# Order of the row transposes and the q products in an attention and feed-forward kernel

## The chip, the cores and the metric

The kernel runs on one core of a Trainium2 chip. The metric is the device time of one execution in microseconds (us). PE is TensorE, DVE VectorE, ACT ScalarE, POOL GpSimd; SP issues most DMAs.

## The reference

Two blocks follow each other on x of 2 x 2048 rows of 512. The first is cross attention: the rows are normalised, multiplied by w_q, and attend in 16 heads of 32 to 128 context rows per batch; the result goes through w_proj, is scaled by tanh of a gate and added to x. The second is a feed-forward block with weights that are stored as integers with scales.

```python
    x = x + jnp.tanh(g_xattn[0]) * _L0_xattn_ref(_layernorm(x, axis=-1), ctx_1024, mask_BxS2_ik0, ...)
    x = x + jnp.tanh(g_ffn[0]) * _L0_ffn_ref(_layernorm(x, axis=-1), ...)
...
        q = (xn @ w_q).reshape(B, N1, HEADS, HEAD_DIM).transpose(0, 2, 1, 3)
        attn = jnp.einsum('bhqd,bhkd->bhqk', q, k) * SCALE
        attn = jax.nn.softmax(attn, axis=-1)
        out = jnp.einsum('bhqk,bhkd->bhqd', attn, v)
        return out @ w_proj + b_proj
```

## The kernel before, in words

The rows are cut into 8 chunks of 512 (CHUNK). Attention is done in 32 units: unit v is chunk v // 4 and a group of four heads, m = v % 4, which is one block of 128 columns of q. Each product is split for accuracy into a high and a low part, so that a block of the sum costs three matmuls (`split_product`, lines 238 to 240). The feed-forward block (`feed_forward`) runs afterwards and is not changed.

Attention is a pipeline that is written out by hand: each engine has a function `step(i, k)` that does its work for several units at once, and semaphores tie the engines together. Step k (here always counted as one number, 8 i + k) runs from -8 to 37. Steps 8 to 23 are a loop, the others are unrolled. In step k PE does, in this order (`step`, from line 656):

- `scores_for_max(k + 1)`, L581: four matmuls of q_hi with the keys into two banks ps_max, in two pairs; DVE takes a maximum from each (`take_max`, L885), and a bank is free again when it has.
- `queries(k + 2)`, L238 to L240 into ps_qm: 12 matmuls in two halves of 6. The first half stands between the two pairs of L581, the second behind the second pair. ACT then writes q_hi (L762), DVE writes q_lo from ps_qm and q_hi (L892), and SP stores both to DRAM and loads them back in another layout (q_pack) for the scores.
- `turn_x(k + 6)`, L634 into ps_xp: 4 transposes of normalised rows (AHEAD is 6). They wait for the rows (norm_ready), for ACT to have copied the block before (xt_f_ready), and for DVE to have taken the projection of tile k - 6 out of ps_xp (x1_ready, `add_residual`, L930). ACT copies the block twice (`take_x`, xt_hi L784 and xt_f L787), POOL makes xt_lo (L1177).
- `weighted_values(k - 1)`, L619 and L623, which wait for the low parts of the probabilities, p_lo: two from DVE (L922), two from POOL (L1189).
- `turn_maxima(k + 1)`, L589; ACT copies the result to max_row (L794).
- the scores of unit k, L604, four matmuls into two banks ps_s, with the projection of tile k - 5 (`project`, L238 to L240 into ps_xp) between them. ACT takes two exponentials from each (`probabilities`, p_f L773 and p_hi L775), and L604 of the third waits for p_hi of the first.

ps_xp is one bank; the transposes and the projection share it. From step 5 on the projection uses it. DVE's order in a step is: maxima of the first pair, L930, maxima of the second pair, half of the row work, q_lo, the other half of the row work, the sums' inverse (L901 to L906), p_lo of two heads, o_f (L914). The row work is that of the layer normalisation, and it is not the same in each step: four L938 in steps with k % 4 == 3 (two ahead of q_lo and two behind it), two L955 behind q_lo in steps with k % 4 == 0, one on each side of q_lo in steps with k % 4 == 1, none in the others. POOL turns the statistics into scales (L1199 to L1211) in the steps with k % 4 == 3, ahead of its p_lo.

Ahead of step -1 PE also computes the values (L728), and in step -1 ACT takes the maxima ahead of everything else. In step 0 the exponentials wait for setup_over, which DVE gives behind q_lo (`value_rest`).

Of the kernel before, what the change touches and what calls it, by code (L numbers as in the profile page):

```python
# [48 lines left out]
def after(eng, semaphore, count):  # L49

    if not isinstance(count, int) or count > 0:
        eng.wait_ge(semaphore, count)
# [191 lines left out]
def attention(nc, env):  # L244
# [16 lines left out]
    B, D, KB, FB, TT, KEYS, NCHUNK, SCALE = (g(n) for n in ("B", "D", "KB", "FB", "TT", "KEYS", "NCHUNK", "SCALE"))  # L261
# [9 lines left out]
    UNITS = NCHUNK * KB  # L271
    PER = 2 * KB
    LOOPS = UNITS // PER
    AHEAD = KB + 2
# [3 lines left out]
    with ExitStack() as scope:  # L278
# [87 lines left out]
        def real(i, k, n):  # L366

            return not isinstance(i, int) or 0 <= PER * i + k < n
# [31 lines left out]
        def normal_rows(i, c):  # L400

            return x_rows(c) if real(i, KB * c, UNITS) else x_norm
# [156 lines left out]
        def _(pe):  # L559
            def queries(i, k, blocks):  # L560

                v, c, m = PER * i + k, (k // KB) % 2, k % KB
                if 0 in blocks:
                    after(pe, xt_hi_ready, KB * (2 * i + k // KB + 1))
                    after(pe, xt_lo_ready, KB * (2 * i + k // KB + 1))
                    after(pe, q_lo_ready, v)
                block = slice(m * P, (m + 1) * P)
                last = split_product(nc, ps_qm[:, :], [(wq_hi[:, n, block], wq_lo[:, n, block]) for n in range(KB)],
                                     [(xt_hi[c][:, n, :], xt_lo[c][:, n, :]) for n in range(KB)], blocks)
                if KB - 1 in blocks:  # L570
                    last.then_inc(q_done, 1)

            def scores_for_max(i, k, tiles):

                v, b, m = PER * i + k, (k // KB) % 2, k % KB
                after(pe, q_hi_ready, v + 1)
                for t in tiles:
                    after(pe, max_taken, TT * v + t - 1)
                    if t == 1:
                        after(pe, max_row_ready, v)  # L580
                    nc.tensor.matmul(ps_max[t % 2][:, :], q_hi[k % 2][:, t * P:(t + 1) * P],  # L581
                                     k_hi[:, m, b, :, :].rearrange("p j n -> p (j n)"),
                                     start=True, stop=True).then_inc(max_done, 1)

            def turn_maxima(i, k):
                v = PER * i + k
                after(pe, max_taken, TT * (v + 1))
                for t in range(TT):
                    last = nc.tensor.transpose(ps_max[1][0:HG, t * P:(t + 1) * P], maxima[k % 2][:, t, :], ident[:, :])  # L589
                last.then_inc(max_turned, 1)  # L590
# [16 lines left out]
            def weighted_values(i, k):  # L607


                v, b, m = PER * i + k, (k // KB) % 2, k % KB  # L610
                after(pe, p_hi_ready, HG * (v + 1))
                after(pe, p_lo_dve, lo_counts(i, k)[0])
                after(pe, p_lo_pool, lo_counts(i, k)[1])
                after(pe, o_f_ready, v)
                terms = [(v_parts[0], p_hi), (v_parts[1], p_hi), (v_parts[0], p_lo)]
                for n, (part, probs) in enumerate(terms):
                    for j in range(HG):
                        h = HG * m + j
                        nc.tensor.matmul(ps_o[HEAD * j:HEAD * (j + 1), :], part[:, b, h * HEAD:(h + 1) * HEAD], probs[j][:, :],  # L619
                                         start=(n == 0), stop=(n == len(terms) - 1))  # L620
                for n, probs in enumerate((p_hi, p_lo)):
                    for j in range(HG):
                        last = nc.tensor.matmul(ps_den[HEAD * j:HEAD * (j + 1), :], scale16[:, :], probs[j][:, :],  # L623
                                                start=(n == 0), stop=(n == 1))
                last.then_inc(pv_done, 1)

            def turn_x(i, k):

                job, n = PER * i + k, k % KB
                after(pe, norm_ready, TT * (2 * i + k // KB + 1))  # L630
                after(pe, xt_f_ready, job)
                after(pe, x1_ready, job - AHEAD - 5)
                for t in range(TT):
                    last = nc.tensor.transpose(ps_xp[:, t * P:(t + 1) * P], normal_rows(i, k // KB)[:, t, n * P:(n + 1) * P],  # L634
                                               ident[:, :])
                last.then_inc(xt_turned, 1)
# [19 lines left out]
            def step(i, k):  # L656


                first, second = range(KB // 2), range(KB // 2, KB)
                if real(i, k + 1, UNITS):  # L660
                    scores_for_max(i, k + 1, (0, 1))
                if real(i, k + 2, UNITS):
                    queries(i, k + 2, first)
                if real(i, k + 1, UNITS):
                    scores_for_max(i, k + 1, (2, 3))
                if real(i, k + 2, UNITS):
                    queries(i, k + 2, second)
                if real(i, k + AHEAD, UNITS + KB):
                    turn_x(i, k + AHEAD)
                if real(i, k - 1, UNITS):  # L670
                    weighted_values(i, k - 1)
                if real(i, k + 1, UNITS):
                    turn_maxima(i, k + 1)
                if real(i, k, UNITS):
                    scores(i, k, 0)
                    scores(i, k, 1)
                if real(i, k - 5, UNITS) and not real(i, k - 5 + KB, UNITS):
                    if k % 2:
                        for blocks in (first, second):
                            project(i, k - 5, blocks)  # L680
                            project(i, k - 4, blocks)
                    return
                if real(i, k - 5, UNITS):
                    project(i, k - 5, first)
                if real(i, k, UNITS):
                    scores(i, k, 2)
                if real(i, k - 5, UNITS):
                    project(i, k - 5, second)
                if real(i, k, UNITS):
                    scores(i, k, 3)  # L690
# [66 lines left out]
        def _(act):  # L757
# [19 lines left out]
            def take_x(i, k):  # L777
                job, n = PER * i + k, k % KB
                gain, shift, hi = (gx_c, bx_c, xt_hi) if real(i, k, UNITS) else (h_gain, h_shift, ht_hi)
                if not real(i, k, UNITS):  # L780
                    act.wait_ge(scales_ready, 1)
                after(act, xt_turned, job + 1)
                after(act, q_done, KB * (2 * i + k // KB - 1))
                nc.scalar.activation(hi[k // KB % 2][:, n, :], ps_xp[:, :], ACT.Identity, bias=shift[:, n:n + 1],  # L784
                                     scale=gain[:, n:n + 1]).then_inc(xt_hi_ready, 1)
                after(act, xt_lo_ready, job - 1)
                nc.scalar.activation(xt_f[n % 2][:, :], ps_xp[:, :], ACT.Identity, bias=shift[:, n:n + 1],  # L787
                                     scale=gain[:, n:n + 1]).then_inc(xt_f_ready, 1)

            def take_maxima(i, k):  # L790
                v = PER * i + k
                after(act, max_turned, v + 1)
                after(act, max_packed[k % 2], 16 * HG * before_in_slot(i, k))
                nc.scalar.copy(max_row[k % 2][:, :], ps_max[1][0:HG, :]).then_inc(max_row_ready, 1)  # L794
# [8 lines left out]
            def step(i, k):  # L803
                first_maxima = isinstance(i, int) and PER * i + k == -1
                if first_maxima:
                    take_maxima(i, k + 1)
                if real(i, k + 2, UNITS):
                    take_queries(i, k + 2)
                if real(i, k + AHEAD, UNITS + KB):
                    take_x(i, k + AHEAD)  # L810
                if real(i, k + 1, UNITS) and not first_maxima:
                    take_maxima(i, k + 1)
                if real(i, k, UNITS):
                    for j in range(HG):
                        probabilities(i, k, j)
                if real(i, k - 1, UNITS):
                    outputs_hi(i, k - 1)
                if isinstance(i, int):
                    last_steps(PER * i + k)
# [808 lines left out]
```

## Time and profile before

| | |
|---|---|
| runs | 1099.59 us median of 3 (1096.32 to 1099.66) |
| the profiled execution | 1091.72 us, its span 1089.9 us |
| PE | 1030.1 us busy, 95% of the span |
| DVE | 648.7 us, 60% |
| ACT | 398.8 us, 37% |
| POOL | 329.1 us, 30% |
| attention | up to about 400 us of the span |

The profile is one execution. Times count from the start of its span. A busy time of PE includes the modelled end of each matmul, so that matmuls which follow each other overlap in it: the distance between two starts tells how long one takes. In brackets behind an instruction stands how long its engine was idle before it, and which instruction released it. "x4" means that four alike were merged.

### The profile page before, as it was taken

The page shows a single profiled execution, that of the slowest core. Times are in us where ns is not written, and L with a number is a line of the kernel's source. Part 1 is how long each engine was busy: PE and PEld are TensorE (multiplying, and loading weights), DVE is VectorE, ACT ScalarE, POOL GpSimd, SP SyncE. Part 2 cuts the span into 40 slices and gives each one's busy share as a digit, 9 for nine tenths or more (in the row PEclk, how much of TensorE's full clock was granted, in tenths as well). Part 3 has the DMA queues.
Part 4 walks back from the last instruction along what each step waited for, and adds up shares of the span by engine and source line. Part 5 has one row for each costly group of instructions (what it writes and reads, how often), then busy time and mean ns, then how long its engine had stood idle before and what let it go on. Part 6 is the DMA issues. An engine that isn't in the chain of part 4 may idle for free.

```text
span 1089.9 us, 15131 instructions
## 1 busy us (share of the span) xinstructions
PE 1030.1 (95%) x5182; PEld 561.6 (52%) x5182; DVE 648.7 (60%) x1071; ACT 398.8 (37%) x612; POOL 329.1 (30%) x338
## 2 busy tenths in 40 slices
PE   5787999999989797999999999999999999999998
PEld 3455767767767453444444444444444444444443
DVE  5678989889877767785344435335346345335322
ACT  3467777877767622341121121121121121121111
POOL 4456667667756332202101102102102102012000
PEclk9889999999999999999999999999999999999999
DMA  7575777777766679202002002001000100200101
GB/s 277 126 206 160 218 196 213 221 225 200 215 171 173 203 221 343 91 1 78 1 1 78 1 1 77 1 1 42 37 1 31 47 1 1 78 1 1 39 1 39
DMA packets 61473, 109.38 MB, mean 100 GB/s; under 512 B 9656, under 2 KB 10848, under 8 KB 60896
## 3 DMA queue, kind: packets, MB, share of 16 engines
q1 hardware_dynamic: 58632, 104.11, 31.4%
q10 hardware_dynamic: 2776, 4.40, 1.3%
q8 instruction: 41, 0.67, 0.3%
q14 instruction: 24, 0.20, 0.1%
HBM read 72.57 MB, written 33.55 MB: 97 GB/s over the span
## 4 chain that ended last, share of the span: by engine, by line
PE 57%; DVE 3%; issue 1%; DMA 1%; ACT 1%; DVEq 0%; SPq 0%
PE ps_z L1428 9%; PE ps_z L1427 9%; PE ps_z L1429 9%; PE ps_y L238 9%; PE ps_y L239 9%; PE ps_y L240 9%; PE ps_h L1441 1%; DMA s_raw<-in_L_ffn_fc_scales 1%; DVE w_f L192 1%; ACT w_hi L183 1%; DVE x_in L1521 0%; DVE y_hi L1490 0%; DVE w_lo L195 0%; DVE x_stats L1543 0%; DVE x L1513 0%
## 5 line engine op out<-in xcount | busy, mean ns | idle before, releaser
L1464 ACT ACTIVATE y_f<-ps_y,cols,ffn_scales 128x512 f32<-128x512 f32 x128 | 99.3, 776 | 490.3 <-PE ps_y L240 490.3
L1490 DVE TENSOR_SCALAR y_hi<-y_f,ffn_scales 128x512 f16<-128x512 f32 x128 | 70.1, 548 | 331.4 <-ACT y_f L1464 331.4
L1427 PE MATMUL ps_z<-w_hi,y_hi 128*128 128x512 f16 x512 | 194.8, 381 | 7.0 <-DVE w_lo L195 7.0
L238 PE MATMUL ps_y<-ht_hi,w_hi 128*128 128x512 f16 x512 | 194.1, 379 | 1.5 <-PEq L278 1.5
L1428 PE MATMUL ps_z<-w_lo,y_hi 128*128 128x512 f16 x512 | 194.8, 381 | 0.0
L1429 PE MATMUL ps_z<-w_hi,y_lo 128*128 128x512 f16 x512 | 194.6, 380 | 0.0
L240 PE MATMUL ps_y<-ht_hi,w_lo 128*128 128x512 f16 x512 | 194.1, 379 | 0.0
L239 PE MATMUL ps_y<-ht_lo,w_hi 128*128 128x512 f16 x512 | 194.1, 379 | 0.0
L1492 DVE SCALAR_TENSOR_TENSOR y_lo<-y_f,ffn_scales,y_hi 128x512 f16<-128x512 f32 x128 | 103.2, 806 | 4.6
L773 ACT ACTIVATE p_f<-ps_s,fill_col 128x512 f32<-128x512 f32 x128 | 86.2, 673 | 4.0 <-PE ps_s L604 3.5
L775 ACT ACTIVATE p_hi<-ps_s,fill_col 128x512 f16<-128x512 f32 x128 | 85.4, 667 | 0.0
L1427 PEld LDWEIGHTS ps_z<-w_hi,y_hi 128*128 128x128 f16 x512 | 50.3, 98 | 65.4 <-DVE w_lo L195 8.0
L885 DVE TENSOR_REDUCE maxima<-ps_max 128x4 f32<-128x512 f32 x128 | 81.9, 680 | 2.5 <-PE ps_max L581 2.2
L1189 POOL TENSOR_TENSOR p_lo<-p_f,p_hi 128x512 f16<-128x512 f32 x58 | 68.2, 1182 | 47.7 <-ACT p_hi L775 47.1
L238 PEld LDWEIGHTS ps_y<-ht_hi,w_hi 128*128 128x128 f16 x512 | 50.1, 98 | 62.6 <-issue 2.4
L1429 PEld LDWEIGHTS ps_z<-w_hi,y_lo 128*128 128x128 f16 x512 | 50.3, 98 | 60.9 <-issue 0.8
L240 PEld LDWEIGHTS ps_y<-ht_hi,w_lo 128*128 128x128 f16 x512 | 50.1, 98 | 60.4
L239 PEld LDWEIGHTS ps_y<-ht_lo,w_hi 128*128 128x128 f16 x512 | 50.1, 98 | 60.1
L1428 PEld LDWEIGHTS ps_z<-w_lo,y_hi 128*128 128x128 f16 x512 | 50.2, 98 | 57.4 <-issue 0.6
L1586 POOL TENSOR_TENSOR ln_a<-x_mean_var,eps 128x4 f32<-128x4 f32 x7 | 1.6, 223 | 235.6 <-DVE x_mean_var L1548 235.6
L1571 POOL TENSOR_TENSOR x<-x,b_rows 128x512 f32<-128x512 f32 x16 | 25.9, 1644 | 141.5 <-DVE x L1521 141.5
L1571 POOL TENSOR_TENSOR x_in<-x_in,b_rows 128x512 f32<-128x512 f32 x16 | 25.8, 1643 | 138.3 <-DVE x_in L1521 138.3
(203 smaller groups left out, 1606.6 us busy)
## 6 DMA issues: line engine op xcount, KB each, us to landing
q_pack<-q_dram SPq DMA_DIRECT2D x96, 256.0 KB, 4.0
q_dram<-q_hi SPq DMA_DIRECT2D x32, 256.0 KB, 3.3
q_dram<-q_lo SPq DMA_DIRECT2D x32, 256.0 KB, 3.7
x_dram<-x_out SPq DMA_DIRECT2D x32, 256.0 KB, 4.8
x_res<-in_x SPq DMA_DIRECT2D x28, 256.0 KB, 4.7
q_raw<-in_L_ffn_fc_q SPq DMA_DIRECT2D x6, 1024.0 KB, 10.7
s_raw<-in_L_ffn_fc_scales SPq DMA_DIRECT2D x6, 1024.0 KB, 13.9
x_in<-in_x SPq DMA_DIRECT2D x4, 1024.0 KB, 7.7
```

The costliest lines, as they stand in the source:

```text
L238: nc.tensor.matmul(out, s_hi, m_hi, start=(k == 0), stop=False)
L239: nc.tensor.matmul(out, s_hi, m_lo, start=False, stop=False)
L240: last = nc.tensor.matmul(out, s_lo, m_hi, start=False, stop=(k == n - 1))
L773: nc.scalar.activation(p_f[j][:, :], ps_s[j % 2][:, :], ACT.Exp, bias=fill_col[:, b:b + 1]).then_inc(p_f_ready, 1)
L775: nc.scalar.activation(p_hi[j][:, :], ps_s[j % 2][:, :], ACT.Exp, bias=fill_col[:, b:b + 1]).then_inc(p_hi_ready, 1)
L885: nc.vector.reduce_max(maxima[k % 2][:, t, :], ps_max[t % 2][:, :].rearrange("p (j n) -> p j n", j=HG), AX.X).then_inc(max_taken, 1)
L1427: nc.tensor.matmul(ps_z[t][:, :], hi, w2_hi[:, f, :], start=(f == 0), stop=False)
L1428: nc.tensor.matmul(ps_z[t][:, :], hi, w2_lo[:, f, :], start=False, stop=False)
L1429: last = nc.tensor.matmul(ps_z[t][:, :], lo, w2_hi[:, f, :], start=False, stop=(f == FB - 1))
L1464: nc.scalar.activation(y_f[f % 2][:, :], ps_y[f % 2][:, :], ACT.Silu, bias=b1_c[:, f:f + 1], scale=y_unscale).then_inc(y_f_ready, 1)
L1490: nc.vector.tensor_scalar(y_hi[f % 4][:, :], y_f[f % 2][:, :], y_scale, None, ALU.mult).then_inc(y_hi_ready, 1)
L1492: nc.vector.scalar_tensor_tensor(out=y_lo[f % 4][:, :], in0=y_f[f % 2][:, :], scalar=y_scale, in1=y_hi[f % 4][:, :], op0=ALU.mult, op1=ALU ...
```

## The change

In PE's step the four transposes of `turn_x` come ahead of the second half of the q products instead of behind it. In ACT's step the two copies of `take_x` come ahead of q_hi (`take_queries`) instead of behind it. Nothing else is changed; DVE, POOL and SP have the same instructions in the same order.

```diff
--- before.py
+++ after.py
@@ -663,10 +663,10 @@
                     queries(i, k + 2, first)
                 if real(i, k + 1, UNITS):
                     scores_for_max(i, k + 1, (2, 3))
+                if real(i, k + AHEAD, UNITS + KB):
+                    turn_x(i, k + AHEAD)
                 if real(i, k + 2, UNITS):
                     queries(i, k + 2, second)
-                if real(i, k + AHEAD, UNITS + KB):
-                    turn_x(i, k + AHEAD)
                 if real(i, k - 1, UNITS):
                     weighted_values(i, k - 1)
                 if real(i, k + 1, UNITS):
@@ -804,10 +804,10 @@
                 first_maxima = isinstance(i, int) and PER * i + k == -1
                 if first_maxima:
                     take_maxima(i, k + 1)
+                if real(i, k + AHEAD, UNITS + KB):
+                    take_x(i, k + AHEAD)
                 if real(i, k + 2, UNITS):
                     take_queries(i, k + 2)
-                if real(i, k + AHEAD, UNITS + KB):
-                    take_x(i, k + AHEAD)
                 if real(i, k + 1, UNITS) and not first_maxima:
                     take_maxima(i, k + 1)
                 if real(i, k, UNITS):
```

PE in step 3 before. The names: ps_max is L581, ps_qm the q products of unit 5, ps_xp the transposes, ps_o the weighted values.

```order
L581 MATMUL ps_max<-k_hi,q_hi 128x512 x2
L238 MATMUL ps_qm<-xt_hi,wq_hi 128x512
L239 MATMUL ps_qm<-xt_lo,wq_hi 128x512
L240 MATMUL ps_qm<-xt_hi,wq_lo 128x512
L238 MATMUL ps_qm<-xt_hi,wq_hi 128x512
L239 MATMUL ps_qm<-xt_lo,wq_hi 128x512
L240 MATMUL ps_qm<-xt_hi,wq_lo 128x512
L634 MATMUL ps_xp<-ident,x_in 128x128 x4
L619 MATMUL ps_o<-p_hi,v 32x512 x8
```

And the same place as a difference:

```order
 L581 MATMUL ps_max<-k_hi,q_hi 128x512 x2
-L238 MATMUL ps_qm<-xt_hi,wq_hi 128x512
-L239 MATMUL ps_qm<-xt_lo,wq_hi 128x512
-L240 MATMUL ps_qm<-xt_hi,wq_lo 128x512
-L238 MATMUL ps_qm<-xt_hi,wq_hi 128x512
-L239 MATMUL ps_qm<-xt_lo,wq_hi 128x512
-L240 MATMUL ps_qm<-xt_hi,wq_lo 128x512
 L634 MATMUL ps_xp<-ident,x_in 128x128 x4
+L238 MATMUL ps_qm<-xt_hi,wq_hi 128x512
+L239 MATMUL ps_qm<-xt_lo,wq_hi 128x512
+L240 MATMUL ps_qm<-xt_hi,wq_lo 128x512
+L238 MATMUL ps_qm<-xt_hi,wq_hi 128x512
```

The transposes moved up by six matmuls, to the place directly behind the second pair of L581; the weighted values now follow the q products. It is the same in each step from -2 to 29.

ACT in steps -2 to 0, before:

```order
L762 ACTIVATE q_hi<-ps_qm 128x512
L784 ACTIVATE xt_hi<-ps_xp,cols 128x512
L787 ACTIVATE xt_f<-ps_xp,cols 128x512
L794 CAST max_row<-ps_max 4x512
L762 ACTIVATE q_hi<-ps_qm 128x512
L784 ACTIVATE xt_hi<-ps_xp,cols 128x512
L787 ACTIVATE xt_f<-ps_xp,cols 128x512
L861 ACTIVATE v<-ps_o,v_scale 128x512
```

and now:

```order
L784 ACTIVATE xt_hi<-ps_xp,cols 128x512
L787 ACTIVATE xt_f<-ps_xp,cols 128x512
L762 ACTIVATE q_hi<-ps_qm 128x512
L794 CAST max_row<-ps_max 4x512
L784 ACTIVATE xt_hi<-ps_xp,cols 128x512
L787 ACTIVATE xt_f<-ps_xp,cols 128x512
L762 ACTIVATE q_hi<-ps_qm 128x512
L861 ACTIVATE v<-ps_o,v_scale 128x512
```

Two copies now stand between the copy of the maxima of step -1 (L794) and q_hi.

## Rows read from the trace of the kernel before

**Rows 1.** Busy by stretch: PE, PEld, DVE, ACT, POOL (instructions); PEclk, DMA share, GB/s.
```profile
200.00:260.00 60.00, 58.77 (x362) 42.45 (x360) 53.18 (x94) 46.35 (x80) 42.11 (x43) 1.00 0.76 223
```

**Rows 2.** Timeline of PE, steps 15 and 16: start, duration (us), what it is.
```profile
205.71 0.63 PE L581 MATMUL ps_max<-k_hi,q_hi 128*128 128x512 f32 x2
208.00 0.39 PE L238 MATMUL ps_qm<-xt_hi,wq_hi 128*128 128x512 f32 x1
209.36 0.60 PE L634 MATMUL ps_xp<-ident,x_norm 128*128 128x128 f32 x4
209.89 0.61 PE L619 MATMUL ps_o<-p_hi,v 128*32 128x512 f16 x8
...
213.57 0.50 PE L604 MATMUL ps_s<-q_pack,k_pack 97*128 97x512 f32 x1
213.91 0.40 PE L238 MATMUL ps_xp<-wp_hi,o_hi 128*128 128x512 f32 x1
215.52 0.62 PE L581 MATMUL ps_max<-k_hi,q_hi 128*128 128x512 f32 x2
...
219.16 0.60 PE L634 MATMUL ps_xp<-ident,x_norm 128*128 128x128 f32 x4
220.44 0.61 PE L619 MATMUL ps_o<-p_hi,v 128*32 128x512 f16 x8 [0.68 <-POOL p_lo L1189]
...
226.08 0.63 PE L581 MATMUL ps_max<-k_hi,q_hi 128*128 128x512 f32 x2
```

**Rows 3.** Timeline of DVE in the same steps.
```profile
206.21 1.27 DVE L885 TENSOR_REDUCE maxima<-ps_max 128x4 f32<-128x512 f32 x2
207.41 0.67 DVE L930 TENSOR_TENSOR x_out<-ps_xp,x_res 128x512 f32<-128x512 f32 x1
...
210.40 0.66 DVE L892 SCALAR_TENSOR_TENSOR q_lo<-ps_qm,q_hi 128x512 fp32r<-128x512 f32 x1
...
216.01 1.27 DVE L885 TENSOR_REDUCE maxima<-ps_max 128x4 f32<-128x512 f32 x2
...
220.19 0.69 DVE L892 SCALAR_TENSOR_TENSOR q_lo<-ps_qm,q_hi 128x512 fp32r<-128x512 f32 x1 [1.12 <-ACT q_hi L762]
220.80 2.33 DVE L955 TENSOR_SCALAR x_in<-x_in,x_mean_var,ln_r 128x512 f32<-128x512 f32 x2
...
226.58 1.28 DVE L885 TENSOR_REDUCE maxima<-ps_max 128x4 f32<-128x512 f32 x2
```

**Rows 4.** Timeline of ACT, step 15.
```profile
209.56 0.60 ACT L762 ACTIVATE q_hi<-ps_qm 128x512 fp32r<-128x512 f32 x1 [1.88 <-PE ps_qm L240]
210.05 0.78 ACT L784 ACTIVATE xt_hi<-ps_xp,cols 128x512 fp32r<-128x512 f32 x1
210.72 0.78 ACT L787 ACTIVATE xt_f<-ps_xp,cols 128x512 f32<-128x512 f32 x1
...
212.86 0.66 ACT L775 ACTIVATE p_hi<-ps_s,fill_col 128x512 f16<-128x512 f32 x1
```

**Rows 5.** Timeline of POOL, steps 15 and 16.
```profile
214.06 0.21 POOL L1199 TENSOR_TENSOR ln_a<-x_mean_var,eps 128x4 f32<-128x4 f32 x1
...
217.92 2.28 POOL L1189 TENSOR_TENSOR p_lo<-p_f,p_hi 128x512 f16<-128x512 f32 x2
```

**Rows 6.** Timeline of PE and ACT in the first steps.
```profile
38.67 0.66 PE L634 MATMUL ps_xp<-ident,x_norm 128*128 128x128 f32 x4 [1.24 <-DVE x_norm L955]
...
52.91 0.73 PE L581 MATMUL ps_max<-k_hi,q_hi 128*128 128x512 f32 x2 [0.72 <-ACT q_hi L762]
...
51.79 0.57 ACT L794 CAST max_row<-ps_max 4x512 fp32r<-4x512 f32 x1 [10.98 <-PE ps_max L589]
```

**Rows 7.** Step 25 into 26: DVE, then PE.
```profile
316.28 2.89 DVE L922 TENSOR_TENSOR p_lo<-p_f,p_hi 128x512 f16<-128x512 f32 x2
...
320.52 1.30 PE L581 MATMUL ps_max<-k_hi,q_hi 128*128 128x512 f32 x2 [3.04 <-DVE maxima L885]
```

**Rows 8.** DVE's subtraction L922, all its 70: minimum, median, maximum in ns.
```profile
L922 DVE TENSOR_TENSOR p_lo<-p_f,p_hi x70: 647/691/1634, 61.5 to 379.5; 128x512 f16<-128x512 f32 x70
```

## The prediction

> **What bounds the kernel now.** I read the busy times by stretch first, then the timelines of PE, DVE, ACT and POOL over two steps of attention, then the rows of the first and the last steps. The change touches attention alone. In the middle of it PE is busy 58.77 of 60 us at the full clock, DVE 53.18 [rows 1]: PE sets the pace and DVE is close behind it. I count a step from T, the start of its first L581. Step 15 runs from 205.71 to 215.52, 9.81 us; step 16 takes 10.56 us, because L619 there waits for POOL's p_lo: 1.28 us from L634 to L619, where step 15 needs 0.53, so 0.75 more [rows 2]. POOL's p_lo ends at 217.92 + 2.28 = 220.20 [rows 5].
>
> DVE has little room. In step 15 it starts the maxima 0.50 after T (206.21), as soon as PE delivers, and ends L930 at 207.41 + 0.67 = 208.08, T + 2.37. It writes q_lo at 210.40 (T + 4.69) and from there works 5.61 us without a gap to the next maxima at 216.01, 0.49 after the next T. In step 16 q_lo starts at T + 4.67 and the work behind it, with two L955, takes 6.39 us to 226.58, again 0.50 after the next T, 226.08 [rows 2, 3]. So in these two kinds of steps whatever makes q_lo later reaches the next step, unless PE is later by as much. Steps 14 and 17 have less work on DVE.
>
> **The change part by part.** Nothing is added or removed: 4 transposes pass 6 matmuls on PE, two copies pass q_hi on ACT. No DMA, no queue of SP and no instruction of POOL or DVE changes place; q_hi's and q_lo's stores only become ready later.
>
> *The transposes' wait.* L634 may start when L930 has freed ps_xp. Before, it came at T + 3.65 (209.36), 1.28 after L930's end. Now its place is behind the second pair of L581, where L238 starts today, T + 2.29 (208.00) [rows 2]; L930 ends at T + 2.37 [rows 3], so PE waits. What a restart costs: L604 at 213.57 waited for p_hi, which ended at 212.86 + 0.66 = 213.52 [rows 4]; the next matmul starts at 213.91, 0.39 after the release, where two running matmuls stand 0.23 apart (0.63 for a pair that includes a last one of 0.40) [rows 2]. So an instruction that waits starts in effect 0.16 after its release: T + 2.53, which is 0.24 lost. I take 0.25. The lower bound is the 0.08 by which L930 is late; nothing less, since no row shows an earlier L930 after T. DVE's start is tied to T, so the loss does not shrink from step to step. The wait exists from step 6 (no projection uses ps_xp before) to step 29: 24 x 0.25 = **+6.0 us**, bounds 1.9 and 7.
>
> *q_hi.* The second half of q now starts 0.53 (four transposes, [rows 2]) behind T + 2.53, and q_hi starts 1.56 after that half does (209.56 less 208.00) [rows 2, 4]: T + 4.62 instead of T + 3.85. The copies run meanwhile: L784 and L787 started at 210.05 and 210.72, the second ended at 211.50, so they need 1.45 [rows 4]; from T + 3.2 they end about T + 4.6, just in time. So the move on ACT costs nothing by itself in the steady steps; had they been behind, it would be some 0.1. q_lo can start 0.65 after q_hi's start (0.60 and the release): T + 5.27. In step 15 that is 0.58 later than 4.69. PE's next T is 0.25 later, so DVE starts the next maxima 0.33 later than now: 0.82 after T.
>
> *Step 16 and those like it (8, 12, 16, 20).* L930 ends 0.33 later as well, T + 2.70, and the transposes start at T + 2.86: 0.57 lost instead of 0.25. But PE stood 0.75 for POOL here. POOL gets xt_f over 1 us sooner, and its scale chain (L1199 at 214.06) then waits only for DVE's statistics, some 0.7 before today; p_lo would end about 219.5 [rows 5], before PE asks. So these steps cost 0.57 - 0.75 = -0.18, not +0.25; step 24 is alike: 5 x -0.43 = **-2.2**, bounds -3.8 (all of 0.75 comes back) and 0.
>
> *The steps behind them (9, 13, 17, 21).* In step 16 q_hi starts at T + 2.86 + 0.53 + 1.56 = T + 4.95, q_lo at T + 5.60, and DVE reaches the next maxima 6.39 later, T + 11.99. PE is there at T + 9.81 + 0.57 = T + 10.38. DVE would start 1.6 after T instead of 0.5, and L930, and so the transposes, are 1.1 later: 4 x 1.1 = **+4.4**. Bounds: the two L955 take 2.33 us together [rows 3], and if they no longer fall beside POOL's work they may be about 1 us shorter, which leaves nearly 0; above, if L922 is held up once by POOL's work as well, 1634 - 691 ns [rows 8], 4 x (1.1 + 0.94) = 8.2. I take the middle, since the two rows of step 16 are what the new step is nearest to. Step 25 has four L955 and a DVE that is already late: PE waits 3.04 for it in step 26 [rows 7]; later q_lo adds 0.58 - 0.25 = **+0.3**.
>
> *The first steps.* In step -2 PE did the second half of q while x_norm was made, and then still waited 1.24 for it [rows 6]. Now that half stands behind the wait: 208.00 to 209.36 is 1.36 [rows 2], **+1.4**. In step -1 ACT copies the maxima (51.79) and then q_hi, for which PE waits 0.72 [rows 6]; the two copies now stand between, 2 x 0.67 = **+1.3**. In step 0 the first exponentials wait for work that stands behind q_lo on DVE, and q_lo is later by the transposes' 0.53 [rows 2], **+0.5**. No other work hides these, since PE, ACT and DVE all follow from there. Bounds 1 and 4.
>
> Sum: 6.0 - 2.2 + 4.4 + 0.3 + 3.2 = **+11.7 us**. Against the profiled execution (1091.72 us, span 1089.9) that is 1103.4. The median of the runs is 1099.59, 7.9 above the profiled execution; the forecast goes by the median: **1111.3**. The rest of the program starts later by the same time and keeps its length.
>
> **The rivals.** (1) *POOL's relief wins, and the kernel is faster.* POOL gets xt_f over 1 us earlier in each step, so that L619 finds p_lo ready. In the five steps like 16 that is worth 5 x 0.75 = 3.8 [rows 2]. It decides if L634 starts before about T + 2.35, so that its own wait costs next to nothing; the first steps then have to stay at their lower bound, 1. That gives 1099.6 - 3.8 + 1 = 1096.8, and with the 3.2 that I count for the first steps 1099.0, no change. For it: L930 is late by only 0.08, and ACT stood idle 1.88 before q_hi [rows 4]. Against: rows 2 and 3 put L930's end behind PE's arrival in both steps, and a restart has cost 0.16 more.
>
> (2) *DVE and POOL get in each other's way.* L922 on DVE takes 691 ns in the median and up to 1634 [rows 8]; behind step 25 two of them took 2.89 [rows 7], where two at the median's pace take some 1.3 (my estimate from that row). DVE's p_lo in step 16 would move to about T + 10.2, next to POOL's p_lo at T + 10.8, where today a gap lies between. One collision costs up to 1634 - 691 = 0.94; in 4 steps +3.8, and in the stretches after them a little more: 1115 to 1117. By the Trainium skill, "SBUF — State Buffer", section "Who interferes with whom", a DVE instruction with two SBUF inputs and a GpSimd instruction that reads SBUF exclude each other, and the one that issues second is fully blocked; the spread of L922 fits that, and by the rule a later DVE would lose a whole POOL instruction each time it comes second.
>
> (3) *The clock.* After PE's wait of 3.04 the pair of L581 took 1.30 instead of 0.63 [rows 7]: half the clock for a while. If waits of 1.4 us in step 17 and its kind also bring the clock down for some ten matmuls (0.2 each, 2 us), 4 steps give +8: 1119.
>
> (4) *The change does nothing in the middle* because PE's queue of other waits absorbs it: only +3.2 from the start, 1103.
>
> **How the numbers follow.** Forecast case, 1107 to 1115: 0.50. Rival 2: 0.13. Rival 3: 0.10. Rival 4: 0.09. Rival 1: 0.10 with no change and 0.08 faster. What a measurement can tell from no change is about 0.3%, 3.3 us. Rival 4 sits on that line, half of it counts as no change. Slower: 0.50 + 0.13 + 0.10 + 0.05 = 0.78; same 0.14; faster 0.08. The range leaves out the faster case and the upper half of the clock's: 1100 to 1118.
>
> **What would show it.** Right: L634 in the steps from 6 on starts about 2.5 us after L581 with a wait for DVE x_out of 0.1 to 0.3, and 1 to 1.5 in steps 9, 13, 17, 21; L619 no longer waits for POOL p_lo in step 16; q_lo at T + 5.3; L581 of step 0 starts 2.7 later than 52.91, and the end of attention some 12 later. Wrong: no wait ahead of L634, steps of 9.81 us, or step 17 as long as step 15.

## The result and the profile after

| | before | after |
|---|---|---|
| median of the runs (us) | 1096.14 (6 runs, 1091.39 to 1099.66) | 1105.75 (6 runs, 1103.57 to 1110.62) |
| ratio to before, 95% interval | 1 | 1.0101 (1.0077 to 1.0126) |
| profiled execution, its span (us) | 1091.72, 1089.9 | 1103.57, 1101.8 |
| granted clock of the profiled execution | 0.983 | 0.979 |

The change makes the kernel slower by 1.01%: 11.1 us on 1096.1, with the interval from 8.4 to 13.8. The profiled executions lie 11.9 apart. Forecast were +11.7 us and 1111.3; the time came out 1105.75. Of these 5.5 us 3.5 are the base: the forecast stood on a median of three runs, 1099.59, and with three more it is 1096.14. The other 2.1 are 11.7 less 9.6, the distance of the two medians in the table.

The busy times of the same stretch as in [rows 1], after:

```profile
200.00:260.00 60.00, 59.19 (x344) 40.86 (x345) 49.63 (x87) 45.71 (x77) 40.39 (x37) 1.00 0.71 208
```

PE seems busier (59.19 against 58.77) with fewer matmuls (344 against 362). The waits hide in modelled ends of matmuls, so they are read from starts. Here is PE's timeline after, steps 15, 16 and 17 (start, duration, instruction; in brackets idle time and what ended it):

```profile
214.18 0.63 PE L581 MATMUL ps_max<-k_hi,q_hi 128*128 128x512 f32 x2
...
216.66 0.63 PE L634 MATMUL ps_xp<-ident,x_norm 128*128 128x128 f32 x4
218.60 0.62 PE L619 MATMUL ps_o<-p_hi,v 128*32 128x512 f16 x8
...
224.24 0.62 PE L581 MATMUL ps_max<-k_hi,q_hi 128*128 128x512 f32 x2
...
226.90 0.66 PE L634 MATMUL ps_xp<-ident,x_norm 128*128 128x128 f32 x4
228.87 0.61 PE L619 MATMUL ps_o<-p_hi,v 128*32 128x512 f16 x8
...
234.51 0.63 PE L581 MATMUL ps_max<-k_hi,q_hi 128*128 128x512 f32 x2
236.79 1.10 PE L581 MATMUL ps_max<-k_hi,q_hi 128*128 128x512 f32 x2 [0.28 <-DVE maxima L885]
237.99 0.66 PE L634 MATMUL ps_xp<-ident,x_norm 128*128 128x128 f32 x4
...
245.62 0.62 PE L581 MATMUL ps_max<-k_hi,q_hi 128*128 128x512 f32 x2
```

Step 15 is 10.06 us long (9.81 before), step 16 10.27 (10.56), step 17 11.11 (9.81). The transposes start at T + 2.48, T + 2.66 and T + 3.48; the place they took was free at T + 2.29 [rows 2]. And L619 of step 16 has no wait for POOL any more. DVE's timeline over the same steps:

```profile
214.64 1.28 DVE L885 TENSOR_REDUCE maxima<-ps_max 128x4 f32<-128x512 f32 x2
215.83 0.68 DVE L930 TENSOR_TENSOR x_out<-ps_xp,x_res 128x512 f32<-128x512 f32 x1
...
219.34 0.69 DVE L892 SCALAR_TENSOR_TENSOR q_lo<-ps_qm,q_hi 128x512 fp32r<-128x512 f32 x1 [0.41 <-ACT q_hi L762]
...
224.97 1.27 DVE L885 TENSOR_REDUCE maxima<-ps_max 128x4 f32<-128x512 f32 x2
...
229.82 0.69 DVE L892 SCALAR_TENSOR_TENSOR q_lo<-ps_qm,q_hi 128x512 fp32r<-128x512 f32 x1 [1.78 <-ACT q_hi L762]
230.43 2.19 DVE L955 TENSOR_SCALAR x_in<-x_in,x_mean_var,ln_r 128x512 f32<-128x512 f32 x2
...
234.28 1.25 DVE L922 TENSOR_TENSOR p_lo<-p_f,p_hi 128x512 f16<-128x512 f32 x2
236.05 1.28 DVE L885 TENSOR_REDUCE maxima<-ps_max 128x4 f32<-128x512 f32 x2
```

This is the chain of the forecast. L930 ends at 216.51 in step 15 and the turn starts at 216.66. q_lo comes at T + 5.16 in step 15 and T + 5.58 in step 16, where DVE has stood 1.78 for q_hi and still has both L955, the sums' inverse and two L922 to do. It begins the maxima 0.46, 0.73 and 1.54 after T in steps 15, 16 and 17, and in step 17 PE's second pair of L581 and the turn wait for it. POOL's p_lo of step 16, which PE waited for before, now ends at 228.41, ahead of L619 at 228.87:

```profile
226.12 2.29 POOL L1189 TENSOR_TENSOR p_lo<-p_f,p_hi 128x512 f16<-128x512 f32 x2
```

Where the 11.9 us of the two traces went, from the starts of the steps (before, then after):

| steps | before | after | difference | forecast |
|---|---|---|---|---|
| to the start of step 1 | 63.16 | 68.61 | +5.4 | +3.2 |
| 14 light steps (6, 7, 10, 11, 14, 15, 18, 19, 22, 23, 25, 27 to 29) | 136.91 | 140.15 | +3.2 (each 0.14 to 0.28) | +3.5 |
| 8, 12, 16, 20, 24 | 52.49 | 51.48 | -1.0 (each -0.10 to -0.29) | -0.9 |
| 9, 13, 17, 21 | 39.30 | 44.15 | +4.9 (each 1.08 to 1.30) | +5.4 |
| 26 | 14.52 | 14.09 | -0.4 | +0.5 |
| start of step 30 | 359.34 | 371.42 | +12.1 | +11.7 |

Steps 1 to 5 kept their length. The forecast column has its terms put together by step; only the first row missed by much. There the windows show PE's clock. First the changed kernel (length, PE busy, granted clock, DMA share, GB/s):

```profile
34.00:37.00 3.00, 0.41 (x1) 0.50 0.36 67
37.00:40.00 3.00, 2.16 (x7) 0.50 0.93 194
40.00:44.00 4.00, 4.00 (x10) 0.73 0.94 202
```

and the same windows before:

```profile
34.00:37.00 3.00, 3.00 (x8) 0.53 0.06 12
37.00:40.00 3.00, 1.76 (x8) 1.00 0.97 194
40.00:44.00 4.00, 4.00 (x11) 1.00 0.95 202
```

PE's timeline after, steps -2 to 0:

```profile
37.84 1.11 PE L634 MATMUL ps_xp<-ident,x_norm 128*128 128x128 f32 x4 [3.42 <-DVE x_norm L955]
38.60 0.78 PE L238 MATMUL ps_qm<-xt_hi,wq_hi 128*128 128x512 f32 x1
...
41.31 4.03 PE L728 MATMUL ps_o<-wkv,ctx_t 128*128 128x512 f32 x8
...
48.64 0.70 PE L581 MATMUL ps_max<-k_hi,q_hi 128*128 128x512 f32 x2
...
56.81 0.73 PE L581 MATMUL ps_max<-k_hi,q_hi 128*128 128x512 f32 x2 [2.05 <-ACT q_hi L762]
...
59.94 1.01 PE L581 MATMUL ps_max<-k_hi,q_hi 128*128 128x512 f32 x2 [0.68 <-DVE maxima L885]
```

With the second half of q behind x_norm, PE stands 3.42 us there instead of 1.24 [rows 6], and goes on at the lower clock, 1.2 GHz (0.50). The clock was low in both kernels when PE took up the first half; before, PE then worked through both halves and was back at 2.4 GHz (1.00) from 37 on, in time for the transposes. From the transposes to the start of step -1 it takes 48.64 - 37.84 = 10.80 us, before 46.06 - 38.67 = 7.39: +3.4, where +1.4 was forecast. Of the 3.4 the six q products take 2.71 (38.60 to 41.31) for the forecast 1.36, the transposes 0.76 for 0.49, and the first eight L728 3.87 (41.31 to 45.18) for 3.44. (The program reached this place 0.83 earlier in the trace of after, in instructions that the change does not touch; so of +6.3 made by the three steps +5.4 is seen at step 1.)

### The profile page after: what moved, and what is told of

It is laid out like the page before. It is cut to its first block, busy times and chain, and to the rows that moved or that the text cites. A ratio compares the mean times of both kernels' runs of the same rounds, so it can differ in the third digit from the quotient of the medians.

```text
span 1101.8 us, 15131 instructions
## 1 busy us (share of the span) xinstructions
PE 1039.3 (94%) x5182; PEld 556.9 (51%) x5182; DVE 639.3 (58%) x1071; ACT 400.9 (36%) x612; POOL 333.3 (30%) x338
## 4 chain that ended last, share of the span: by engine, by line
PE 57%; DVE 3%; DMA 1%; issue 1%; ACT 1%; DVEq 0%; SPq 0%
PE ps_z L1427 9%; PE ps_z L1428 9%; PE ps_z L1429 9%; PE ps_y L238 9%; PE ps_y L240 9%; PE ps_y L239 9%; PE ps_h L1441 1%; DMA s_raw<-in_L_ffn_fc_scales 1%; DVE w_f L192 1%; ACT w_hi L183 1%; DVE w_lo L195 0%; DVE x_in L1521 0%; DVE y_hi L1490 0%; DVE x_stats L1543 0%; DVE x L1513 0%
## 6 DMA issues: line engine op xcount, KB each, us to landing
q_raw<-in_L_ffn_fc_q SPq DMA_DIRECT2D x6, 1024.0 KB, 10.7
```

## The experiments

Every ratio is to the kernel before on the same chip, with its 95% interval; differences in us are that ratio, less 1, times 1094. "Light" steps are those of the table above.

**The middle alone.** The change from step 1 on, the old order in steps -2 to 0:

```diff
+early = isinstance(i, int) and PER * i + k < 1
-if real(i, k + AHEAD, UNITS + KB):
+if real(i, k + AHEAD, UNITS + KB) and not early:
     turn_x(i, k + AHEAD)
 if real(i, k + 2, UNITS):
     queries(i, k + 2, second)
+if real(i, k + AHEAD, UNITS + KB) and early:
+    turn_x(i, k + AHEAD)
```

and the same for the copies on ACT. 

> The change from step 1 on; steps -2, -1 and 0 keep the old order on TensorE and ScalarE. The two traces differ by 5.4 us at the start of step 1 and by 6.7 us more from there to step 30. Theory (the two parts add up): the kernel is 6 to 7 us slower than before instead of 11. Rival (what the first steps lose is lost anyway to a later wait): still about 11 us slower.

Measured: 1.0050 (1.0030 to 1.0070), +5.5 us (3.3 to 7.7), where 6 to 7 were expected. The middle costs about half of the whole, and the first steps the rest: 5.6 by the ratios, 5.4 by the two traces. In this trace steps 6 to 29 take 249.91 us, in that of the whole change 249.87, before 243.21. The same places in the traces of all runs tell which part is the clock's. From the transposes of step -2 to the start of step -1, seven of nine kernels with the old order there took 7.39 us and two 9.08 (this one: 38.57 to 47.65, at a granted clock of 0.80 from 37 to 40 and 0.72 from 40 to 44); the three with the new order on PE took 10.80, 11.31 and 11.25. So the old order is fast in most traces, and the new one was slow in all three.

**PE's move alone** (the second hunk of the change left out). 

> Only TensorE's move; ScalarE keeps q_hi ahead of the two copies. Theory (the transposes' wait for L930 and the later q products carry the loss; ScalarE's move matters only in steps -1 and 0, and gives GpSimd its early start): step -1 loses 1.3 us less and step 0 some 1 us less, step 16 and its kind cost 0.6 more than before instead of -0.2, step 17 and its kind 0.6 instead of 1.2; in all about 9 us slower than before. Rival (ScalarE's order is what makes q_hi late in the middle): 3 to 5 us slower only.

Measured: 1.0158 (1.0133 to 1.0184), +17.3 us: worse than both moves together, which neither theory had. The reason stands in ACT's order. ACT's timeline, step 14 of this kernel (T = 207.86, next T = 218.25):

```profile
212.71 0.60 ACT L762 ACTIVATE q_hi<-ps_qm 128x512 fp32r<-128x512 f32 x1 [2.87 <-PE ps_qm L240]
...
213.86 0.78 ACT L787 ACTIVATE xt_f<-ps_xp,cols 128x512 f32<-128x512 f32 x1
214.53 0.56 ACT L794 CAST max_row<-ps_max 4x512 fp32r<-4x512 f32 x1
```

and of the changed kernel, step 14 too (T = 204.21):

```profile
207.42 0.78 ACT L784 ACTIVATE xt_hi<-ps_xp,cols 128x512 fp32r<-128x512 f32 x1 [1.24 <-PE ps_xp L634]
208.10 0.77 ACT L787 ACTIVATE xt_f<-ps_xp,cols 128x512 f32<-128x512 f32 x1
208.82 0.60 ACT L762 ACTIVATE q_hi<-ps_qm 128x512 fp32r<-128x512 f32 x1
210.46 0.58 ACT L794 CAST max_row<-ps_max 4x512 fp32r<-4x512 f32 x1 [1.04 <-PE ps_max L589]
```

With PE alone changed ACT stands 2.87 us for q_hi while the turned rows lie ready, and then has three copies back to back, so max_row comes behind them at T + 6.67. With both moved, the two copies fill that idle time and max_row comes at T + 6.25, after a wait of 1.04. The exponentials and the work behind them follow max_row, so with PE alone the light steps from 6 to 23 take 10.28 to 10.40. Before, max_row came at T + 6.01 in step 14: it is 0.65 later here and 0.24 later with both moves, and the step is 0.64 and 0.22 longer. Steps 12, 16 and 20 take 11.20 to 11.40, since POOL's p_lo is late there: L619 of step 16 starts at T + 5.76 after a wait of 1.05. Steps 9, 13, 17 and 21 gain by it (10.01 to 10.27, where both moves together have 10.88 to 11.11). In all, ACT's move is worth some 6 us beside PE's (17.3 less 11.1, each uncertain by some 2.5). The forecast had called it free in the steady steps ("costs nothing by itself"); it saves.

**ACT's move alone** (the first hunk left out). 

> Only ScalarE's move; TensorE keeps the transposes behind the q products, so that q_hi waits for both copies. Theory (VectorE has no room behind q_lo): q_hi starts at T + 5.75 instead of T + 3.85 and q_lo at T + 6.4, steps 16 and 17 and their kind lose 1.5 to 2.3 us each, the light steps 0.3; 15 to 28 us slower. Rival (VectorE has slack behind q_lo, and the wait for L930 was all): at most 3 us slower, from the first steps.

Measured: 1.0341 (1.0318 to 1.0365), +37 us; the sign and the place were expected, the size was not. The copies wait for the old place of the transposes and hold q_hi back to T + 5.7 in step 15 and T + 7.2 in step 16. In the trace steps 9, 13, 17 and 21 are 4.9 to 6.3 us longer each, where 1.5 to 2.3 were expected. A step like 17 shows what makes it so dear. DVE, POOL and PE of this kernel (that step starts at 252.46):

```profile
253.25 2.90 DVE L922 TENSOR_TENSOR p_lo<-p_f,p_hi 128x512 f16<-128x512 f32 x2
```
```profile
252.88 2.73 POOL L1189 TENSOR_TENSOR p_lo<-p_f,p_hi 128x512 f16<-128x512 f32 x2 [1.58 <-ACT p_hi L775]
```
```profile
257.41 1.10 PE L581 MATMUL ps_max<-k_hi,q_hi 128*128 128x512 f32 x2 [2.95 <-DVE maxima L885]
```

Two L922 take 2.90 beside POOL's own p_lo, where they take 1.25 alone, and PE then stands 2.95 us. This is the collision of rival 2, in a kernel in which DVE is late enough for it. Behind the wait comes rival 3 too: from 259.1 to 262.4, in step 17, the granted clock is 0.50, and it falls in each of the four steps. What that costs is seen best in the kernel with the transposes between the blocks and the copies first, below.

**The rows' work in the idle time of DVE.** In steps like 16 DVE waits for q_hi, and does both L955 afterwards. One of the two comes ahead of q_lo instead:

```diff
-if k % KB == 0 and spread and half == 1:
-    normalise_rows(i, c, range(TT // 2))
+if k % KB == 0 and spread:
+    normalise_rows(i, c, range(half, half + 1))
```

On the changed kernel: 

> The changed kernel, and in the steps with k % 4 == 0 VectorE does one of its two L955 ahead of q_lo, in time in which it waits for q_hi. Theory (step 17 and its kind lose because VectorE's work behind a later q_lo ends after TensorE's arrival): steps 9, 13, 17, 21 fall from about 11.0 to 10.1 us, 3.8 us less in all, so some 7 us slower than before. Rival (step 17 loses to something else, such as GpSimd's hold on VectorE's second read): unchanged, 11 us slower.

Measured: 1.0056 (1.0035 to 1.0077), +6.1. Steps 9, 13, 17 and 21 fall to 10.00 to 10.07 us from 10.88 to 11.11; the turn of step 17 comes at T + 2.38 (237.26 after 234.88). So their length came from q_lo's place ahead of two L955, as the forecast had it.

On the kernel before: 

> The kernel before, with one L955 ahead of q_lo in the steps with k % 4 == 0. Theory (before the change step 16 is set by GpSimd's p_lo, and VectorE is ready just in time): no change, within 1 us. Rival (VectorE sets step 16 as well): 2 to 4 us faster.

Measured: 0.9990 (0.9975 to 1.0004), no change: step 16 keeps its 10.56 us, since POOL bounds it there.

**The transposes between the two blocks of the second half**, from step 1 on, so that L930 has ended when PE comes:

```diff
 if real(i, k + 2, UNITS):
-    queries(i, k + 2, second)
+    queries(i, k + 2, second[:1])
 if real(i, k + AHEAD, UNITS + KB):
     turn_x(i, k + AHEAD)
+if real(i, k + 2, UNITS):
+    queries(i, k + 2, second[1:])
```

ACT keeps its old order here. 

> From step 1 on the transposes stand in the middle of the second half of q, behind its first block of three matmuls, so that L930 has ended when they come; ScalarE keeps q_hi first. Theory (0.25 us per step is the wait for L930): no wait ahead of L634, steps like 14 and 18 take 9.81 us as before; q_hi is 0.53 later and GpSimd gets xt_f about 0.5 later, which costs 0.5 to 0.7 in every fourth step; about 3 us slower than before. Rival (the transposes cost 0.25 wherever they break the products): 6 to 7 us slower.

Measured: 1.0060 (1.0048 to 1.0072), +6.6. The number is the rival's; the trace divides it. The turn of the light steps comes at T + 2.98 to 3.16, 0.48 or more behind L930's end, so nothing is left of that wait. Steps 8, 12, 16, 20 and 24 are 3.6 us longer in all (12, 16, 20 and 24 take 11.2 to 11.4), since L619 waits for POOL, in step 16 until T + 5.76: xt_f, and POOL's work behind it, is again later than in the change. But the light steps are longer as well, 2.4 us in all (9.84 to 10.03). The next run asks whether the place of the transposes costs that, or ACT's order.

The same with ACT's copies first: 

> As the run with the transposes in the middle of the second half of q (from step 1 on), but ScalarE makes the two copies ahead of q_hi, as the change does. In that run the wait for L930 was down to 0 to 0.18 us and steps like 14 still took 10.01 us, since the copy of the maxima and the exponentials came 0.2 later behind the copies on ScalarE. Theory (that delay is ScalarE's order): steps like 14 and 18 fall to 9.8 to 9.85 us, GpSimd gets xt_f in time so that steps 12, 16 and 20 take 10.1 to 10.3 us, but q_hi starts at T + 5.1, which steps 13, 17 and 21 pay with about 1.3; 3 to 5 us slower than before. Rival (the transposes cost 0.25 wherever they break the products): steps like 14 stay at 10.0.

Measured: 1.0148 (1.0126 to 1.0169), +16; the total was missed. PE's timeline of this kernel, one light step:

```profile
203.52 0.63 PE L581 MATMUL ps_max<-k_hi,q_hi 128*128 128x512 f32 x2
...
206.49 0.60 PE L634 MATMUL ps_xp<-ident,x_norm 128*128 128x128 f32 x4
...
213.29 0.62 PE L581 MATMUL ps_max<-k_hi,q_hi 128*128 128x512 f32 x2
```

A turn at T + 2.97 gives a step of 9.77: the loss of 0.25 comes from the wait for L930, and not from transposes that stand among the q products. It goes by way of max_row, which comes at T + 6.03 in step 14 here, as before the change (6.01), and at T + 6.25 with it. Steps 12, 16 and 20 take 10.6 to 10.7 (10.1 to 10.3 expected). But steps 9, 13, 17 and 21 take 12.0 to 13.7, since DVE's pair of L922 runs into POOL's p_lo (2.23 beside 2.93). Each was expected to lose about 1.3.

The collision is not all of it. Steps 13 and 17 of this kernel (length, busy of PE, PEld, DVE, ACT, POOL, granted clock, DMA share, GB/s):

```profile
191.48:203.52 12.04, 10.33 (x62) 6.92 (x61) 10.41 (x18) 7.74 (x14) 6.93 (x5) 1.00 0.54 154
233.79:247.44 13.65, 11.91 (x61) 8.02 (x60) 10.55 (x18) 7.74 (x14) 6.94 (x5) 0.87 0.49 135
```

PE waits 1.57 and 1.58 for DVE's maxima in them, and the pair of L922 takes 2.23 and 2.22. But in step 17 the granted clock falls behind the wait (0.50 from 238.2 to 241.5), and the step is 1.6 longer. Steps 9 and 21 are like 17. So of the 3.8 to 3.9 us by which steps 9, 17 and 21 are longer than 9.8, some 1.6 are the clock's, and rival 3 was real, in kernels that make PE wait this long.

**POOL's relief, without the change.** Rival 1's gain came from POOL; here it is had by POOL's own order, `bias_residual` ahead of `x_lo`:

```diff
+if real(i, k - 5, UNITS):
+    bias_residual(i, k - 5)
 if real(i, k + AHEAD, UNITS + KB):
     x_lo(i, k + AHEAD)
-if real(i, k - 5, UNITS):
-    bias_residual(i, k - 5)
```

Alone: 

> The kernel before, with GpSimd's bias (L1162) ahead of xt_lo, and VectorE's rows in their old place. Theory (two halves are needed: with GpSimd's wait gone VectorE's row work behind q_lo is what ends last in step 16, and step 17 pays 0.5 in the second pair of L581; step 26 gains as in the run with both): 4 to 6 us faster than before, steps 8, 12, 16, 20 at 9.8 us and steps 9, 13, 17, 21 at 10.3. Rival (GpSimd alone held these steps): 8 us faster, as with both.

Measured: 1.0013 (0.9995 to 1.0031), no gain where 4 to 6 us were expected. Steps 8, 12, 16, 20 and 24 do fall to 9.74 to 9.89 us, and step 26 from 14.52 to 10.73. But then PE no longer waits in step 16, DVE is late in step 17, and the two p_lo meet. DVE, POOL and PE there (T = 233.75); the second row of DVE and that of POOL is the second instruction of the pair above it:

```profile
229.24 2.83 DVE L955 TENSOR_SCALAR x_in<-x_in,x_mean_var,ln_r 128x512 f32<-128x512 f32 x2
...
233.74 2.23 DVE L922 TENSOR_TENSOR p_lo<-p_f,p_hi 128x512 f16<-128x512 f32 x2
234.31 1.66 DVE L922 TENSOR_TENSOR p_lo<-p_f,p_hi 128x512 f16<-128x512 f32 x1
```
```profile
234.18 2.81 POOL L1189 TENSOR_TENSOR p_lo<-p_f,p_hi 128x512 f16<-128x512 f32 x2 [2.40 <-ACT p_hi L775]
235.38 1.61 POOL L1189 TENSOR_TENSOR p_lo<-p_f,p_hi 128x512 f16<-128x512 f32 x1
```
```profile
237.22 1.10 PE L581 MATMUL ps_max<-k_hi,q_hi 128*128 128x512 f32 x2 [1.48 <-DVE maxima L885]
```

DVE's pair, which began 1.27 ahead of T before, now begins at T: 0.75 because PE came earlier, and 0.5 because the two L955 take 2.83 beside POOL's L1162 and L1177, where they took 2.33 [rows 3]; one with no work of POOL's beside it takes 0.53 (ACT's move alone, at 259.67). Steps 9, 13, 17 and 21 take 10.81, 13.50, 11.95 and 11.91. In step 9 DVE's pair began 0.19 ahead of T and took 1.25 as ever; in step 13 the granted clock fell to 0.50 for a while (0.87 in the mean), in 17 and 21 it stayed at 1.00.

With the early L955, on the kernel before: 

> The kernel before, with one L955 ahead of q_lo in the steps with k % 4 == 0, and GpSimd adds the bias to the residual (L1162) ahead of xt_lo instead of behind it, in time in which it waits for xt_f. Theory (GpSimd's p_lo, 0.75 us late in step 16 and its kind, is all that these five steps lose): 3 to 4 us faster than before. Rival (VectorE or the lock between VectorE and GpSimd takes it back): within 1 us.

Measured: 0.9923 (0.9902 to 0.9945), -8.4 us, twice what was expected, and the fastest version of the study (median 1086.21). Neither edit gives anything alone that is clear of the noise; together the five steps take 9.75 to 9.91 (-3.5 in all), nothing appears behind them, and step 26 takes 10.75 (-3.8). The time comes from POOL's edit, which had the same two gains; what the early L955 adds is that steps 9, 13, 17 and 21 no longer give 8.9 us back, as they did in the trace of POOL's edit alone. DVE of this kernel in step 25, whose rows before were 2.89 for the last pair [rows 7]:

```profile
310.82 2.89 DVE L955 TENSOR_SCALAR x_norm<-x_in,x_mean_var,ln_r 128x512 f32<-128x512 f32 x4
...
315.30 1.25 DVE L922 TENSOR_TENSOR p_lo<-p_f,p_hi 128x512 f16<-128x512 f32 x2
```

**The change on top of it**, from step 1 on: 

> The two moves that made the kernel before about 8 us faster, and on top of them the change from step 1 on. With neither GpSimd nor VectorE late, what is left of the change is the transposes' wait for L930, 0.25 us in each of 24 steps. Theory: 6 us slower than the kernel with the two moves alone, so about 2 us faster than before; all middle steps near 10.0. Rival (the change's loss came from VectorE's and GpSimd's late work only): as fast as with the two moves alone, 8 us faster than before.

Measured: 0.9984 (0.9970 to 0.9997), 0.6% or 6.7 us above the version without it (some 3 either way), as expected. With neither POOL's wait nor late rows left, the middle steps take 9.9 to 10.3, but for step 8 (10.45) and step 26 (11.00). What remains of the change is the later turn, and nothing that it could give back: the light steps grow by 3.4 us in all, and steps 8, 12, 16, 20 and 24 by 0.5 each, where L930 itself ends 0.2 to 0.4 later, as the forecast had it (0.57).

## Why the prediction was right

Slower, at +11.1 us by the ratio against +11.7 forecast; the middle is right in mechanism and, but for step 26, in size, the first steps are not, and that the sum is this close is in part luck. In the traces the first steps cost 6.3 for 3.2, 3.1 too much. Against it stand the 0.8 by which the trace of after was ahead when it came there, which the change did not make, step 26 (1.0 less than forecast), steps 9, 13, 17 and 21 (0.5 less), and the light steps and those like 16 (0.4 less). So +12.1 came out. The measured median, 1105.75, lies in the range of 1100 to 1118 but just below the forecast case, 1107 to 1115, because of the base of three runs.

- *The transposes' wait, +0.25 in each step*: right. The turn came at T + 2.48 for a forecast T + 2.53, and light steps grew by 0.14 to 0.28. A turn 0.5 later without a wait costs nothing (the light step with the turn at T + 2.97).
- *q_hi and q_lo*: q_lo at T + 5.16, forecast T + 5.27. DVE began the maxima of step 16 at 0.73, forecast 0.82.
- *"The move on ACT costs nothing by itself"*: right as far as it goes, but "had they been behind, it would be some 0.1" was wrong: with PE's move alone the light steps take up to 0.44 more than with both, and the kernel 6 us more.
- *Step 16 and its kind*: right, each -0.10 to -0.29 for -0.18. POOL's p_lo ended 0.51 earlier after T (T + 4.17 against T + 4.68), for a forecast 0.7.
- *Step 17 and its kind*: right in mechanism and nearly in size: 1.08 to 1.30 for 1.36. DVE's maxima began at T + 1.54 for 1.6. The two L955 still fell beside POOL's work (2.19 for 2.33), so the lower bound was not reached. The early L955 took it away, as this chain demands.
- *Step 26*: the sign was wrong, -0.42 for +0.5. It is small, and no run isolates it. In both traces the granted clock is at 0.50 for a part of the step.
- *The first steps, +3.2*: the part that failed. "+1.4" for step -2 counted the second half of q at the pace of the full clock. PE's idle time grew from 1.24 to 3.42, the clock was at its lower level behind it, and +3.4 came out. Step -1 was right: 8.17 for 6.85, +1.32 for 1.3. Step 0 took 11.80 for 10.25, +1.55 for 0.5; the reason given was not the main one, since 0.84 of it lies ahead of the transposes, at the second pair of L581, which started at T + 3.13 for T + 2.29. DVE's small L1129 met POOL's wp_lo there. DVE and POOL after:

```profile
57.59 1.34 DVE L1129 TENSOR_SCALAR scale<-all_ones,v_bound 128x32 bf16<-128x32 f32 x1
```
```profile
57.60 2.53 POOL L1277 TENSOR_TENSOR wp_lo<-wp_raw,wp_hi 128x512 fp32r<-128x512 f32 x2
```

Before, it ran ahead of POOL's wp_lo (which began at 55.51) and took 0.24:

```profile
53.69 0.24 DVE L1129 TENSOR_SCALAR scale<-all_ones,v_bound 128x32 bf16<-128x32 f32 x1
```

L1129 ended at 58.93, about when the first of the two wp_lo (2.53 for both) did, so it seems to have stood one of them out. The maxima behind it came later and the second pair of L581 waited 0.68. This is read from the rows; no run isolates it.

The rivals. *1, POOL's relief wins*: the relief came, but from step 6 on L634 never started before T + 2.37. The run with the POOL edit alone shows that even the whole of it gives nothing by itself. *2, DVE and POOL get in each other's way*: they met in the changed kernel too, but there POOL paid. DVE's pair of step 16 began at 234.28 and took 1.25; POOL's first p_lo took 1.64, where its second took 1.16:

```profile
234.93 1.64 POOL L1189 TENSOR_TENSOR p_lo<-p_f,p_hi 128x512 f16<-128x512 f32 x1 [2.60 <-ACT p_hi L775]
```

Nobody waited for that. In three of the experiments DVE paid as well, 1.0 to 1.65 us for a pair, and it decided much of the result. By the Trainium skill, "SBUF — State Buffer", section "Who interferes with whom", the one that issues second is blocked for the whole of the other's instruction. The trace of the POOL edit agrees with it: DVE's second L922 was issued at 234.31 behind POOL's first p_lo (234.18) and ended at 235.97, 0.55 after that one (235.42); POOL's second, issued at 235.38, took 1.61 for 1.16, and ended 1.02 after DVE's. L1129 fits it: 1.34 beside a wp_lo of 1.27. *3, the clock*: not in the steps like 17 of the changed kernel (1.00 in every stretch from 140 to 320 us), but in step -2; and in steps like 17 of the three experiments with the long waits, as shown above. *4, nothing in the middle*: refuted by the run of the middle alone, +5.5.

Open: what L1129 and the clock each cost in the first steps, which no run separates. The wait for L930 itself was removed only by placing the transposes elsewhere, not by a PSUM bank of their own, since all eight are in use; that was not tried.

## What to carry to other kernels

When an instruction is moved ahead in an in-order queue, look up when its buffer comes free: here the transposes arrived 0.08 early and cost 0.14 to 0.28 in each light step. Count also what now stands behind the wait, and on every engine that copies its result: the same move on PE cost 17 us with ACT's queue unchanged and 11 with ACT's copies moved as well. Where a step has two nearly equal bounds (here POOL's p_lo and DVE's rows), lifting one alone may show nothing, as in both runs here; move both, and put work that waits for nobody into the idle time of the engine behind.

A term that moves matmuls behind a wait is costed at the clock that the wait leaves, not at the clock of the row where they ran before.

## What the runs showed of the hardware

- After 3.42 us without work PE ran the transposes and the six q products in 3.47 us (41.31 - 37.84) at a granted clock of 0.50; after 1.24 us, with matmuls before it, at 1.00. In two of nine traces with the old order the same place was slow too, by 9.08 - 7.39 = 1.7 us, in kernels whose PE order does not differ there.
- Steps 1 to 3 took 32.3 us in the trace before, and 34.8 and 34.9 in those of the early L955 and of POOL's edit alone, which have the same code there; step 3 took 9.84 at a granted clock of 0.97, and 11.93 and 11.94 at 0.76. So two traces of one code can differ at a program's start by as much as an edit is worth, which the ratios over many runs average out.
- Behind a wait of 1.44 to 1.68 us in steps like 17 the granted clock fell to 0.50 for a while in four of seven cases (0.87 or 0.88 in the mean of the step), and the step was 1.5 to 1.7 us longer than where it stayed at 1.00 (13.50 for 11.9, 13.6 to 13.7 for 12.04).
- A pair of L922 on DVE took 1.25 us alone and 2.23 or 2.90 beside a pair on POOL, which itself took 2.73 to 2.93 instead of 2.28. In steps like 17 POOL's pair began 0.40 to 0.43 after T in every trace. Where DVE's pair began 0.19 or more ahead of T, its second L922 took 0.68 or 0.69, DVE's maxima began at T + 1.6 or earlier, and the step took at most 11.11. Where it began 0.05 ahead of T or later, its second L922 was issued behind a p_lo of POOL's and took 1.63 to 1.66, the maxima began at T + 2.7 or later, and the step took 11.9 and more. That cliff, with the clock behind it, is what was missed in three totals: ACT's move alone, the POOL edit alone, and the transposes between the blocks with ACT's copies first.
